# Normalisations moved to GpSimd, rotates in one instruction, and loads and last steps reordered in a decoder layer

## What was changed

On GpSimd, the two additions of a rotate become one that reads the second operand with its halves reversed, and the three normalisations of a turn (`normed`) move from VectorE to GpSimd. Gamma, beta and b1 are handed over as one array that is already turned, so one load replaces three loads, a transpose and a copy. The splitting of the weights into high and low parts (`wqkv_low`) is dealt out anew and spread over the first turns; some memsets move. The w1 loads of the first six tiles are issued before the wait for the scattered rows; gelu of tile 0 comes one slot later. The loads of the result rows of sets 0 to 4 stand further apart among the tile loads, set 4 is mixed behind the last tile, and the loads, mixes and moments of sets 5 to 7 go by single batches.

```diff
             def rotate(b, c):
 ...
-                pool.tensor_tensor(o[:, :, 0, :], co[:, :, 0, :], si[:, :, 1, :], ALU.add)
-                pool.tensor_tensor(o[:, :, 1, :], co[:, :, 1, :], si[:, :, 0, :], ALU.add).then_inc(s_rot, 1)
+                pool.tensor_tensor(o, co, si[:, :, ::-1, :], ALU.add).then_inc(s_rot, 1)
+            def normed(norm, n, dst, src):
+                pool.wait_ge(norm.s_rstd, n)
+                return pool.tensor_scalar(dst, src, norm.mv[:, 0, 0:1], norm.rstd[:, 0:1], ALU.subtract, ALU.mult)
 ...                                                 # GpSimd's turn, slot 0, after normalise(b, 0)
+                if t.has(-3):
+                    normed(norm_2, b - 2, x_all[:, b - 3, 0:D], y2[:, :]).then_inc(s_x2, 1)
 ...
-                    for c in POOL_LOWS[1:]:
-                        wqkv_low(c)
+                    wqkv_low(5)
 ...                                                 # GpSimd's turn, slot 3, after rotate(b + 1, 3) and the bias
+                if t.has(-1):
+                    after(pool, s_turned, made(b + 2, B + 1))
+                    after(pool, s_y2, b - 2)
+                    normed(norm_1, b, x1[:, t.ring(-1), :], y1[:, :]).then_inc(s_x1, 1)
+                if t.has(3):
+                    after(pool, s_turned, b + 2)
+                    normed(norm_x, b + 4, xc[:, t.ring(3), :], x_all[:, b + 3, 0:D]).then_inc(s_xc, 1)
 ...                                                 # ScalarE
-            for dst, src in [(ident[:, :], masks[0]), (vec_rows[0:1, :], ...), (vec_rows[1:2, :], ...),
-                             (vec_rows[2:2 + E * FT, :], ...)]:
-                act.dma_start(dst, src).then_inc(s_first, 16)
+            act.dma_start(vec_cols[:, :], vecs).then_inc(s_vec, 16)
+            act.dma_start(ident[:, :], masks[0]).then_inc(s_ident, 16)
 ...                                                 # TensorE and VectorE
-            pe.transpose(probsT_ps[:, 0:2 + E * FT], vec_rows[:, :], ident[...]).then_inc(s_vecT, 1)
-                    dve.tensor_copy(vec_cols[:, :], probsT_ps[:, 0:2 + E * FT]).then_inc(s_vec, 1)
 ...                                                 # loads of the expert tiles
             sp.wait_ge(s_tiles, 1)
+            for u in range(W_RING):
+                load_w1(u)
             for c in range(3):
                 sp.wait_ge(s_scattered[c], SCATTERED[c])
 ...
-                if PAIRS_AFTER <= u < PAIRS_AFTER + FIRST_SETS:
-                    pair(u - PAIRS_AFTER)
+                if u in PAIRS_AT:
+                    pair(PAIRS_AT.index(u))
 ...
-            for k in range(FIRST_SETS, len(SETS)):
-                pair(k)
+            for n in range(GROUPS[1][0], B):
+                late_pair(n)
 ...
-VECTOR_LOWS, POOL_LOWS = [0, 2, 3], [1, 4, 5]
+VECTOR_LOWS, POOL_LOWS = [0, 1, 3, 4], [2, 5]
-PAIRS_AFTER = 33
-MIX_AT = {0: 31, 1: 34, 2: 37, 3: 40, 4: 43}
+PAIRS_AT = [33, 36, 39, 42, 44]
+MIX_AT = {0: 31, 1: 34, 2: 37, 3: 40}
```

More of the change, by code:

```diff
@@ L95, in after, with decoder_kernel @@
         eng.wait_ge(sem, count)
-def decoder_kernel(nc, x, ctx_kv, ln_gamma, ln_beta, w_qkv, w_out, b_out, gate_w, gate_b,
-                   w1, b1, w2, b2, ffn_g, ffn_b, rope, masks, route, ctx_t, out):
+def decoder_kernel(nc, x, ctx_kv, w_qkv, w_out, b_out, gate_w, gate_b,
+                   w1, w2, b2, ffn_g, ffn_b, rope, masks, route, ctx_t, vecs, out):
     with ExitStack() as stack:
@@ L124, in decoder_kernel @@
         xt_ps = ps[:, 4, 0:SLOTS]
-        mix_ps = [ps[:, 2, 0:WIDE * D], ps[:, 6, 0:WIDE * D], ps[:, 7, 0:WIDE * D]]
+        mix_ps = [ps[:, bank, 0:D] for bank in (2, 6, 7, 0, 1, 4)]
         ident = sb("ident", [128, 128])
@@ L141, in decoder_kernel @@
         ropes = sb("ropes", [128, 2, 2, HD])
-        vec_rows = sb("vec_rows", [2 + E * FT, 128])
         vec_cols = sb("vec_cols", [128, 2 + E * FT])
@@ L245, in __init__, with moments @@
                 self.tiles_done = 0
-            def moments(self, dve, tiles, at=0):
+            def moments(self, dve, tiles, at=0, made=None):
                 k = len(tiles)
@@ L251, in moments @@
                 for t, tile in enumerate(tiles):
+                    if made is not None:
+                        dve.wait_ge(s_mixed_pe, made + t + 1)
                     dve.bn_stats(self.stats[:, at + t, :], tile).then_inc(self.s_stats, 1)
@@ L281, in decoder_kernel @@
         s_x = [sem("x_first_loaded"), sem("x_rest_loaded")]
-        s_first = sem("ident_and_vectors_loaded")
+        s_ident = sem("ident_loaded")
         s_rope = sem("rope_tables_loaded")
@@ L301, in decoder_kernel @@
         s_cross = sem("cross_out_made")
-        s_vecT = sem("vec_transposed")
-        s_vec = sem("vec_cols_made")
+        s_vec = sem("vec_cols_loaded")
         s_half = sem("half_set")
@@ L363, in decoder_kernel @@
         s_y_out = [sem(f"tile_out_scattered_{n}") for n in range(Y_RING)]
-        s_paired = [sem(f"pairs_loaded_{k}") for k in range(len(SETS))]
+        s_paired = [sem(f"pairs_loaded_{k}") for k in range(FIRST_SETS)]
+        s_paired_late = [sem(f"late_pairs_loaded_{n}") for n in range(GROUPS[1][0], B)]
         s_gated = sem("first_expert_gated")
@@ L445, in load @@
                 row = sp.value_load(row_of[g][0:1, t:t + 1]).with_bounds(min_val=0, max_val=ROWS[g] - SLOTS)
-                e = sp.value_load(expert_of[g][0:1, t:t + 1]).with_bounds(min_val=0, max_val=E - 1)
                 after(sp, s_xt, u - RING + 1)
@@ L449, in load, with load_w1 @@
                 sp.dma_start(x_in[:, n, :], x_slots[g][bass.ds(row, SLOTS), :]).then_inc(s_x_in[n], 16)
+            def load_w1(u):
+                g, t = group_of(u)
+                e = sp.value_load(expert_of[g][0:1, t:t + 1]).with_bounds(min_val=0, max_val=E - 1)
                 after(sp, s_h, 2 * (u - W_RING) + 2)
@@ L462, in pair, with late_pair @@
                 sp.dma_start(y_pair[:, n0:n1, :, :].rearrange("p n j d -> p n (j d)"), src).then_inc(s_paired[k], 16)
+            def late_pair(n):
+                src = y_tokens[TAKEN + 2 * N * n:TAKEN + 2 * N * (n + 1)].rearrange("(p j) d -> p (j d)", p=N)
+                sp.dma_start(y_pair[:, n, :, :].rearrange("p j d -> p (j d)"), src).then_inc(s_paired_late[n - GROUPS[1][0]], 16)
             def store(k):
@@ L483, in _ @@
                 load(u)
-                if u == PAIRS_AFTER:
+                if u >= W_RING and u != FIRST[1]:
+                    load_w1(u)
+                if u == PAIRS_AT[0]:
                     scattered(TILES[0])
-                if PAIRS_AFTER <= u < PAIRS_AFTER + FIRST_SETS:
-                    pair(u - PAIRS_AFTER)
+                if u in PAIRS_AT:
+                    pair(PAIRS_AT.index(u))
             for k in range(FIRST_SETS - 1):
@@ L499, in _ @@
         def _(act):
-            for dst, src in [(ident[:, :], masks[0]), (vec_rows[0:1, :], ln_gamma.rearrange("(a n) -> a n", a=1)),
-                             (vec_rows[1:2, :], ln_beta.rearrange("(a n) -> a n", a=1)),
-                             (vec_rows[2:2 + E * FT, :], b1.rearrange("e (f p) -> (e f) p", p=128))]:
-                act.dma_start(dst, src).then_inc(s_first, 16)
+            act.dma_start(vec_cols[:, :], vecs).then_inc(s_vec, 16)
+            act.dma_start(ident[:, :], masks[0]).then_inc(s_ident, 16)
             def wqkv_high(c):
@@ L509, in _ @@
             wqkv_high(0)
-            wqkv_high(1)
-            act.wait_ge(s_vec, 1)
+            act.wait_ge(s_vec, 16)
             def turned_copy(u):
@@ L527, in begin, with begin_gelu @@
                 turned_copy(1)
+            def begin_gelu():
                 act.wait_ge(s_tiles, 1)
@@ L547, in drain @@
                     begin()
+                if (b, slot) == (B, 1):
+                    begin_gelu()
                 for u in EARLY.get((b, slot), []):
@@ L605, in iteration @@
                 if b == -2:
-                    for c in range(2, 6):
+                    for c in range(1, 6):
                         wqkv_high(c)
@@ L675, in _ @@
                         gate_first(k)
+            gate_first(FIRST_SETS - 1)
             act.activation(table[:, :], euler[:, :], ACT.Sqrt)
@@ L686, in _ @@
         def _(pool):
-            pool.memset(qT[HD:128, :, 0, :, :], 0.0)
-            pool.memset(qT[0:HD, :, 1, :, :], 0.0).then_inc(s_blank, 1)
-            pool.wait_ge(s_blank, 1)
+            pool.memset(qT[HD:128, :, 0, :, :], 0.0).then_inc(s_blank, 1)
+            pool.wait_ge(s_blank, 2)
             pool.wait_ge(s_half, 1)
@@ L777, in iteration @@
                     norm_x.root(pool, b + 4)
+                if b == -3:
+                    pool.memset(zeros[:, :], 0.0).then_inc(s_zeros, 1)
                 if b == -2:
-                    wqkv_low(POOL_LOWS[0])
+                    wqkv_low(2)
                 if t.has(1):
@@ L821, in _ @@
                         norm_3.root(pool, k + 1, WIDE, k % Z_RING * WIDE)
+            k = FIRST_SETS - 1
```

(58 more changed lines are left out.)

## What the kernel has to compute

```python
x = layernorm(x + attn(x))              # 16 heads of 64, rotary positions, own pre-norm with gamma and beta
x = layernorm(x + xattn(x, ctx, ctx))   # one head, causal mask
x = layernorm(x + ffn(x))               # 8 experts of 128 -> 512 -> 128, gelu, the best 2 of each token, then a norm

def rotate(t):
    t1, t2 = t[..., :32], t[..., 32:]
    return concatenate([t1 * cos - t2 * sin, t2 * cos + t1 * sin], -1)
```

## Where the time went without the edit

| | |
|---|---|
| median of 3 runs | 427.54 us (424.19 to 428.96) |
| profiled execution: its time / span of the trace | 426.16 us / 424.3 us |
| TensorE matmul busy | 373.2 us (88%) |
| VectorE, ScalarE, GpSimd busy | 300.3, 320.4, 300.1 us (71%, 76%, 71%) |
| chain of work that ended last, by engine | TensorE 55%, VectorE 12%, GpSimd 11%, issue 8%, ScalarE 7%, DMA 4% |
| TensorE busy from 120 to 160 us | 39.88 of 40 us |
| TensorE busy from 280 to 320 us | 31.83 of 40 us |
| TensorE busy from 360 to 400 us | 35.84 of 40 us |
| TensorE busy from 400 to 424.3 us | 4.84 of 24.3 us |

### Profiler output for the unedited kernel

One profiled execution on the slowest core, in us unless ns is written; L12 is line 12 of the kernel. 1 busy time (PEld: TensorE's weight loads), 2 busy tenths in 40 slices (PEclk: granted clock), 3 DMA queues, 4 the chain that ended last, 5 costly groups with the idle time before them and its releaser, 6 DMA issues.

```text
span 424.3 us, 10753 instructions
## 1 busy us (share of the span) xinstructions
PE 373.2 (88%) x3081; PEld 337.5 (80%) x3081; DVE 300.3 (71%) x1016; ACT 320.4 (76%) x1104; POOL 300.1 (71%) x382
## 2 busy tenths in 40 slices
PE   2789999999999999999998999957899899879740
PEld 1578998988989889889797897946889899869630
DVE  4766879889888878998687878766253343358846
ACT  5398789788788798888888888867787677867702
POOL 6886767767776787579989789765447678877710
PEclk9899999999999999999999999999999999999965
DMA  7999600000000000000100000016456775687421
GB/s 229 297 414 358 192 2 15 0 15 15 2 12 15 1 15 2 15 14 15 32 18 26 20 15 31 12 39 174 136 158 167 209 209 155 190 272 217 119 93 37
DMA packets 34013, 41.94 MB, mean 99 GB/s; under 512 B 4386, under 2 KB 22852, under 8 KB 33956
## 3 DMA queue, kind: packets, MB, share of 16 engines
q1 hardware_dynamic: 31264, 35.92, 28.2%
q0 software_dynamic: 2496, 5.25, 3.4%
q10 hardware_dynamic: 196, 0.08, 0.1%
HBM read 25.89 MB, written 15.34 MB: 97 GB/s over the span
## 4 chain that ended last, share of the span: by engine, by line
PE 55%; DVE 12%; POOL 11%; issue 8%; ACT 7%; DMA 4%; SPq 2%; ACTq 1%; DVEq 0%; POOLq 0%
PE ps L1279 8%; PE ps L1343 6%; PE ps L1355 6%; PE ps L1299 5%; PE ps L1444 5%; PE ps L1287 5%; PE ps L1254 4%; PE ps L1233 3%; PE ps L1235 3%; PE ps L1234 3%; ACT probs L555 3%; POOL x_slots L709 2%; POOL probs L724 2%; DMA x_in<-x_slots 2%; POOL rot L720 2%
## 5 line engine op out<-in xcount | busy, mean ns | idle before, releaser
L555 ACT ACTIVATE probs<-ps,negmax 128x128 f32<-128x128 f32 x256 | 90.8, 370 | 14.5 <-DVE negmax L843 13.6
L521 ACT ACTIVATE g_sb<-ps,vec_cols 128x128 f32<-128x128 f32 x184 | 57.4, 365 | 18.5 <-PE ps L1343 17.9
L1279 PE MATMUL ps<-kT,qT 128*128 128x128 f32 x512 | 68.5, 277 | 0.0
L724 POOL TENSOR_TENSOR probs<-probs,rden 128x512 f32<-128x512 f32 x64 | 66.7, 1043 | 2.3 <-DVE rden L848 2.2
L1279 PEld LDWEIGHTS ps<-kT,qT 128*128 128x128 f32 x512 | 63.6, 192 | 1.7
L739 POOL DMA_INDIRECT y_tokens<-y_out,y_to x46 | 45.9, 997 | 24.0 <-DVE y_out L991 18.9
L719 POOL TENSOR_TENSOR rot<-rope_cos,rope_sin 128x256 f32<-128x256 f32 x64 | 46.8, 731 | 18.6 <-DVE rope_sin L838 18.2
L562 ACT ACTIVATE probsT<-ps 128x512 f32<-128x512 f32 x64 | 38.7, 605 | 26.3 <-PE ps L1287 26.2
L1343 PE MATMUL ps<-xT,w_in 128*128 128x128 f32 x368 | 56.3, 276 | 1.2 <-ACT g_sb L521 1.2
L1355 PE MATMUL ps<-w_sb,g_sb 128*128 x368 | 56.1, 275 | 0.2 <-DVE y_out L991 0.2
L555 ACT ACTIVATION_READ_ACCUMULATOR probs<-ps,negmax 128x1 f32 x256 | 53.1, 208 | 0.0
(11 more groups left out here) (148 smaller groups left out, 863.2 us busy)
## 6 DMA issues: line engine op xcount, KB each, us to landing
w_in<-in_L_ffn_w_dram SPq DMA_DIRECT2D x46, 256.0 KB, 3.3
x_slots<-zeros SPq DMA_DIRECT2D x8, 680.0 KB, 8.6
x_slots<-zeros SPq DMA_DIRECT2D x8, 408.0 KB, 8.0
x_in<-x_slots SPq DMA_DIRECT2D x46, 68.0 KB, 3.0
y_pair<-y_tokens SPq DMA_DIRECT2D x8, 256.0 KB, 3.6
w_sb<-in_L_attn_w_qkv_dram SPq DMA_DIRECT2D x6, 256.0 KB, 4.7
ctx_in<-in_ctx_dram SPq DMA_DIRECT2D x16, 64.0 KB, 1.8
ctxT_in<-in_ctx_t_dram SPq DMA_DIRECT2D x16, 64.0 KB, 2.0
```

The lines of the kernel that those rows point to most:

```text
L521: ins = act.activation(g_sb[:, u % 2, f, :], h_ps[which][:, j * SLOTS:(j + 1) * SLOTS], ACT.Gelu, bias=vec_cols[:, bass.ds(e * FT + (2 + f ...
L555: e = act.activation(probs[:, t, h, :], score_ps[t % 2][:, h * N:(h + 1) * N], ACT.Exp, bias=negmax[:, t, h:h + 1], accum_out=den[:, t, h: ...
L724: pool.tensor_tensor(probs[:, t, :, :], probs[:, t, :, :], rden[:, t, :].unsqueeze(2).to_broadcast([128, 4, N]), ALU.mult).then_inc(s_prob ...
L1279: ins = pe.matmul(score_ps[t % 2][:, j * N:(j + 1) * N], qT[:, r, side, pair, :], kT[:, r, pair, :], start=True, stop=True)
```

## On the chip

The kernel now needs 2.0% more time.

The changed kernel takes 436.69 us (median, 434.06 to 438.31) against 428.25 us for the kernel before: a ratio of 1.0203, with a 95% interval of 1.0159 to 1.0248. It is slower by 2%. The profiled execution of the changed kernel has a span of 435.0 us, 10.7 us more than before; that is more than the 8.4 us between the medians, since the profiled execution of the kernel before took 426.16 us, less than its median. The kernel before was timed again beside the experiments: its median was 426.34 us beside the first four and 428.23 us beside the last two. Kernels of different groups are therefore compared by their ratio to it.

A forecast was written before the change was run, and what follows sets the result against it. TensorE was taken to bound the middle while GpSimd keeps up, which it does not where it scatters. Headline zero, edges -2.5, -1, -1.5 and -2 us: -7 from 427.5 gives 420.5 us, range 413 to 427.

The forecast's parts named there:

- The headline comes to zero: Stage with scatters, about 85 us: GpSimd's loss of some 1 us and VectorE's relief of about 1 us cancel.
- The strongest way to end slower: On saturated GpSimd, normalisations cost over 1 us in eight turns, reversed read slow as two halves: 433 us; slower 0.10.
- Turns 8 and 9 give back about 1 us: Turns without scatters, paced by VectorE and ScalarE: relieving VectorE of normalisations gains about 1 us.
- The first tile gets w1 early: -1 us: Entry into the expert tiles: early w1 loads, and gelu giving way to the last exponentials, save 1 us.
- Vectors loaded turned, splits spread: -2.5 us at the start: First 20 us: removing a late row load, transpose and copy, and spreading weight splits over turns, saves 2.5 us.
- Row fetches apart -1.5 us, the end -2 us: Expert tiles: less delayed x loads save 1.5 us; end: root and centring moved, shorter load, save 2 us.
- Set 4's work: At the end: set 4's remaining work fits roughly into the wait for the last loads.

## Looking back

### Why the prediction was wrong

It forecast 420.5 us, faster by 7 us; the kernel became slower by 8.4 us (436.69 against 428.25 us). Its sum was 0 for the rotates and normalisations, -2.5 us at the start, -1 us at the entry into the expert tiles and -3.5 us behind it. In the two profiled executions, 10.7 us apart, these stages came out at +5.8, +3.0, +2.9 and -1.0 us.

**The main cause.** GpSimd is the engine that sets the pace of the turns in which it also scatters rows four times, and the change gave it 1.7 us more work a turn. TensorE therefore waited 8.3 us for scaled probabilities between turns 8 and 15, in place of 4.6 us. With the three normalisations put back on VectorE alone, these waits fell to 4.1 us, the stretch from turn 8 to turn 15 took 125.94 us in place of 131.22, and the kernel took 0.9967 of the time of the kernel before in place of 1.0203 (424.76 us). Part of that gain lay at the start and at the entry into the tiles. With them put back only from turn 10 on, where the scatters begin, the waits were 3.7 us, the stretch 124.76 us and the time 425.54 us, 0.9933 of the kernel before. A smaller part is that the moved normalisations came late: TensorE's waits for a normalised batch, transposed by way of ScalarE, grew from 0.6 to 2.0 us in the same stretch. In the changed kernel GpSimd's instructions stood end to end for 19.17 us from a scatter to the same scatter a turn later, and the turn was 19.18 us long, against 17.70 us before. In all, turns 10, 11, 13 and 14 grew by 5.5 us. In turns 3 to 7, without scatters, turns were 16.78 us long before and after: there the extra work was free.

**"The headline comes to zero" was the step that failed, by two sizes.** The prediction named the stage and the engine rightly, but priced the single rotate like the scaling of the probabilities, at 1.04 us; it measured 1.29 us. The scaling reads one whole tensor and four numbers per partition, a rotate reads two whole tensors, and the nearer row was the split of the weights on GpSimd, 128x512 from two whole tensors, at 1283 ns in the profile before. The reversed halves cost nothing beside that row. The Trainium skill, GPSIMD Engine Reference, section 3.1, puts a tensor_tensor from two inputs at 2.6 cycles an element and calls it a floor of the two reads, above the 1.8 cycles of its best loop; the trace agrees in kind, with 1.29 us for two whole inputs against 1.04 us for one whole and one broadcast. The normalisation was priced at 0.632 us after an instruction with one scalar operand; with two it measured 0.80 us. So the rotates gave back 0.7 us a turn instead of 1.7, and the normalisations cost 2.4 instead of 1.9: +1.7 us a turn where +0.2 was forecast. The strongest way to end slower, normalisations on a saturated GpSimd at over 1 us a turn for eight turns (433 us), is what came about in the main, except that the loss fell on four turns, with 0.7 to 2.5 us each, and that the reversed read was not as slow as two halves.

**"Turns 8 and 9 give back about 1 us" did not show.** Turn 8 to 9 took 18.02 us before and 18.36 after, and the next 16.87 and 16.88. With the rotate in halves again and the normalisations left on GpSimd, the first of them took 17.80 us, so VectorE's relief was worth some 0.2 us and the single rotate seems to have cost more than that.

**"The first tile gets w1 early: -1 us" had the wrong sign.** Issues are serial on the loading engine: six w1 loads with their register loads held the first row load back until 6.2 us after the tile list was ready, in place of 1.4 us. The w1 of the first tile was not what that tile waited for. TensorE stood idle for 1.79 us, and its clock then fell to 0.50 for a time, so that the first eight w1 matmuls took 1.93 us in place of 1.12 us. With each w1 load put back behind its row load, turn 15 to 16 fell from 17.79 to 14.46 us, and the ratio to the kernel before from 1.0203 to 1.0130 (431.36 us).

**"Vectors loaded turned, splits spread: -2.5 us at the start" did not come.** The late load is gone, but GpSimd now makes a memset of 1.24 us and a normalisation of 0.81 us before TensorE can transpose the first batch, where VectorE's normalisation took 0.35 us: that transpose starts at 6.72 us, against 6.70 us before. With the normalisations back on VectorE the first exponentials came at 20.95 us, 1.8 us earlier than in the kernel before (22.79), but with the splits dealt out as before on top of that they came at 23.66 us: TensorE's 128x512 matmuls took 0.39 us from 11.5 us on in the one, and 0.63 us until 20.4 us in the other. With the normalisations left on GpSimd, dealing the splits out as before gained nothing (436.45 us). How much of the 25.23 us of the changed kernel's profile belongs to the change isn't settled: a kernel with the same first steps began its exponentials at 23.23 us.

**"Row fetches apart -1.5 us, the end -2 us" was right in sign and too large.** From turn 16 to the end the changed kernel gained 1.0 us, and the other kernels with these two parts 1.2 to 2.5 us. The root ahead of the last send was gone, which brought the last two sends 0.66 us closer together (1.27 us in place of 1.93 us), and the load behind them was 0.37 us shorter, not 0.8 us. Set 4's work fitted into the wait for the loads, as forecast. What follows the load took 16.0 us, against 15.9 us before, so going by single batches gained nothing there. These two parts were not tried alone.

**What stays open.** With the normalisations on VectorE, GpSimd was relieved from 37.03 to 34.52 of 40 us, yet turns 8 to 15 were no shorter than before (125.94 and 125.38 us): turn 8 alone took 0.65 us more. VectorE's normalisations are a candidate. Beside GpSimd's instructions they were stretched from 0.32 to as much as 2.20 us, and beside rotates in one instruction all 48 took 47.4 us, against 38.6 us beside rotates in halves; but that they lengthened the turns was only argued. With the rotate in halves and all else as changed, the kernel took 434.33 us, 1.0147 of the kernel before against 1.0203, with intervals that overlap (1.0098 to 1.0197 and 1.0159 to 1.0248), which leaves the worth of the single rotate undecided.

### What to carry to other kernels

Ask of each stage which engine has no idle time left, and price work that is moved to that engine to a tenth of a microsecond, from a row with the same number of whole input tensors and of scalar operands; here 0.25 us on a rotate and 0.17 us on a normalisation made 1.7 us a turn out of 0.2 us. If work pays only while an engine has room, move it only in those turns. Loads that are moved ahead take issue time on their queue, so put first what the next instruction waits for, not what can be issued first.

### What the runs showed of the hardware

- On GpSimd a 128x512 tensor_tensor took 1.04 us with one whole operand and one broadcast operand and 1.28 to 1.29 us with two whole ones; reading one of them with its halves reversed did not show (1.294 us, against 1.283 us for a plain split of the weights).
- A 128x128 tensor_scalar on VectorE took 0.324 us or up to 2.20 us; the longest began beside a rotate of GpSimd and ended with the scaling behind it. On GpSimd it took 0.80 us (0.79 to 0.93 us). Moved there, the 48 of them cost GpSimd 38.5 us, as much as they had taken on VectorE (38.6 us), and VectorE's busy total fell from 300.3 to 272.0 us.
- Two kernels with the same first steps had their first exponentials 2.0 us apart (25.23 and 23.23 us). In the later one TensorE's granted clock was 1.00 up to 16 us and 0.50, the lower of the two levels, from 17 to 23 us. In that time it stood idle for 1.50 us, waiting for a split of the weights that took 1.82 us beside a rotate of GpSimd, against 0.68 us in the other. That wait didn't bring the clock down, for the clock had fallen before it: four 128x128 matmuls took 0.63 us at 14.44 us and 1.02 us at 16.45 us. In the other kernel the granted clock was 1.00 from 15 to 25 us. There the four matmuls took 1.08 us at 17.07 us all the same, but the 128x512 matmuls behind the wait took 0.39 us, against 0.63 us in the later kernel.
